# Cross-attention and feed-forward block: units of 128 tokens, scores computed once, one order of work per engine

**Profile.** The page is one execution under the profiler, slowest core; times in us unless marked ns, Lnnn a source line. Parts: engine busy times, 40 slices in busy tenths (PEclk is TensorE's granted clock), DMA queues, the critical chain, the costliest instruction groups (busy, mean ns, idle before and its releaser), DMA issues.

```text
span 213.0 us, 2764 instructions; the slowest of 8 cores (200.5 to 213.0 us)
## 1 busy us (share of the span) xinstructions
PE 168.4 (79%) x1028; PEld 118.0 (55%) x1028; DVE 92.9 (44%) x197; ACT 76.4 (36%) x152; POOL 57.3 (27%) x58
## 2 busy tenths in 40 slices
PE   0028969999999789999995775999989998985122
PEld 0018959876776643467794674675855354634010
DVE  1238933423053933018765568211434010439831
ACT  3135694354843434266451210343122232013021
POOL 8125207212280399500132121000000000012651
PEclk9999997999999965579999669555599555556655
DMA  6994039400000000000000000000000000000011
GB/s 162 231 313 119 0 114 298 134 3 3 0 3 0 0 0 3 2 0 0 3 0 0 3 0 0 0 0 0 3 0 2 0 3 2 0 0 0 0 48 50
DMA packets 6509, 7.98 MB, mean 37 GB/s; under 512 B 608, under 2 KB 4832, under 8 KB 6496
## 3 DMA queue, kind: packets, MB, share of 16 engines
q1 hardware_dynamic: 5936, 7.24, 11.2%
q10 hardware_dynamic: 560, 0.56, 1.6%
HBM read 7.28 MB, written 0.52 MB: 37 GB/s over the span
## 4 chain that ended last, share of the span: by engine, by line
PE 69%; DVE 12%; ACT 6%; DMA 4%; issue 2%; POOL 2%; POOLq 1%; SPq 0%; DVEq 0%; ACTq 0%
PE bank L417 8%; PE bank L426 6%; PE bank L441 5%; PE bank L315 4%; PE bank L468 4%; DMA raw_a<-in_wq 4%; PE bank L480 4%; PE bank L317 4%; PE bank L316 4%; PE bank L499 4%; ACT kbd L631 3%; PE bank L389 3%; PE bank L442 3%; DVE xn L872 3%; PE row_bank L315 2%
## 5 line engine op out<-in xcount | busy, mean ns | idle before, releaser
L688 ACT ACTIVATE pT<-bank 77x512 f32<-77x512 f32 x32 | 18.0, 589 | 37.3 <-PE bank L417 32.9
L1039 POOL TENSOR_TENSOR ve<-mv,eps_s 128x2 f32<-128x2 f32 x8 | 2.9, 358 | 96.1 <-DVE mv L866 96.0
L417 PE MATMUL bank<-maxT,pick 32*77 32x256 f32 x64 | 20.8, 428 | 0.0
L902 DVE RECIPROCAL qb<-bank 128x256 f32<-128x256 f32 x4 | 7.0, 1758 | 28.9 <-PE bank L468 28.9
L879 DVE TENSOR_REDUCE rowmax<-bank 128x6 f32<-128x462 f32 (+1 forms) x24 | 12.9, 578 | 14.9 <-PE bank L404 8.7
L366 PE MATMUL bank<-columns_s,xn 128*128 128x128 f32 x24 | 5.2, 354 | 16.6 <-DVE xn L872 16.5
L417 PEld LDWEIGHTS bank<-maxT,pick 32*77 32x77 f32 x64 | 8.5, 174 | 17.2 <-issue 17.2
L914 DVE TENSOR_TENSOR average<-bank,average 128x512 f32<-128x512 f32 (+1 forms) x12 | 7.2, 600 | 19.1 <-ACT average L712 19.1
L315 PE MATMUL bank<-xT_lo,Wq_hi 128*128 128x256 f32 x40 | 13.8, 344 | 1.5 <-DVE xT_lo L851 1.5
L315 PE MATMUL row_bank<-Wo_lo,attT_hi 128*128 128x256 f32 x40 | 13.7, 343 | 1.5 <-issue 1.5
L932 DVE SCALAR_TENSOR_TENSOR attT_lo<-average,columns_s,attT_hi 128x256 fp32r<-128x256 f32 x20 | 10.4, 554 | 9.3 <-ACT attT_hi L722 9.1
(11 more groups left out here) (146 smaller groups left out, 396.9 us busy)
## 6 DMA issues: line engine op xcount, KB each, us to landing
raw_a<-in_wq SPq DMA_DIRECT2D x2, 512.0 KB, 7.6
raw_b<-in_wk SPq DMA_DIRECT2D x2, 512.0 KB, 11.2
raw_c<-in_wv SPq DMA_DIRECT2D x2, 512.0 KB, 12.8
raw_d<-in_wo SPq DMA_DIRECT2D x1, 1024.0 KB, 6.4
x<-in_x SPq DMA_DIRECT2D x2, 256.0 KB, 7.5
out_x<-x SPq DMA_DIRECT2D x2, 256.0 KB, 2.2
rows_s<-in_rows ACTq DMA_DIRECT2D x1, 384.5 KB, 8.4
trig_s<-in_trig SPq DMA_DIRECT2D x1, 260.0 KB, 7.7
```

The source lines that it names most:

```text
L417: return nc.tensor.matmul(o, pick[rows, h:h + 1].to_broadcast([MAXROWS, KEYS]), maxT[b][rows, :], start=False, stop=stop)
L688: nc.scalar.activation(to, o[0:KEYS, :].rearrange("p (h t) -> p h t", h=2), ACT.Exp, scale=float((D0, D1)[layer]) ** -0.5).then_inc(taken, 1)
```

**Old kernel.**

| | before |
|---|---|
| time, three runs | 214.32, 215.81, 217.62 us (median 215.81) |
| span of the profiled execution, slowest core | 213.0 us; its time is given by that span alone |
| spans of the eight cores | 200.5 to 213.0 us |
| PE busy, instructions | 168.4 us (79%), 1028 |
| DVE busy, instructions | 92.9 us (44%), 197 |
| ACT busy, instructions | 76.4 us (36%), 152 |
| POOL busy, instructions | 57.3 us (27%), 58 |
| the chain that ended last | PE 69%, DVE 12%, ACT 6%, DMA 4% |
| granted TensorE clock, slowest core | 0.783 of full speed on average |

**Reference program.**

```python
x = x + L0_xattn(layernorm(x), ctx)    # 16 heads of 64: q, k, v of width 1024, Wo back to 256
x = x + L0_ffn(layernorm(x))           # real(ifft(fft(x) @ w)) + bias: one folded 256x256 matrix
x = x + L1_xattn(layernorm(x), ctx)    # 16 heads of 16
x = x + L1_ffn(layernorm(x))           # rows scaled to 448, rounded to fp8, times an fp8 256x256 weight

# attention, both layers
scores = einsum('qhd,khd->hqk', q, k) / sqrt(D)
out = einsum('hqk,khd->qhd', softmax(scores, axis=k), v)   # then @ Wo.T
```

**Patch.** The work is now staged by unit of 128 tokens, four units a core, and each engine has its own hand-written list of steps; every step has its own semaphore, and each PE step names the PSUM banks that it fills. The scores are computed once, with tokens on partitions, eight heads at a time into two banks. VectorE takes the row maxima and subtracts them on the way from PSUM into the buffer `S`; ScalarE takes the exponentials of eight heads in one instruction in place; VectorE sums them, inverts the sums, and VectorE or GpSimd multiplies the rows by the inverses. TensorE then transposes each head's block, and ScalarE or VectorE copies four blocks at a time into `pT`. The value product follows. Gone are the second score product, the transposed maxima, the matmuls that subtract them, the sums by matmul and the spread inverses. The products of keys, values, layer 1's queries and output and the Fourier map use one plain float32 product in place of three fp32r ones; layer 0's queries and output keep three. Layer 0's value bias is added to the values. Weights are loaded straight to their own buffers.

The steps of unit 1 (`u`), e.g. `max0.1.0`, read: step, unit (sequence for `q0`, `v0`, `v1`, `kexp`), part. An `@` gives the banks. The list `DIRECT` is empty, so its branches are not taken. The core of the diff:

```diff
-CH = 6
-CHUNKS = [(h, min(CH, HEADS - h)) for h in range(0, HEADS, CH)]
-QUADS = HEADS // 4
+UNITS = BATCHES * TT
 ...
+TENSOR = """
+vbias.0.0@0 vbias.0.1@1 turn0.0.0@0 turn0.1.0@1 q0.0.0@2 k0.0.0@3 k0.0.1@2 k0.0.2@3 k0.0.3@2 q0.0.3@3 q0.0.1@2 q0.0.2@3
+rows0.0.0@45 v0.0.0@2 rows0.0.1@67 v0.0.1@3 turn0.2.0@2 fold_sums.0.3@0 fold_sums.0.1@1 k1.0.0@3 v1.0.0@4 T0.0.1@5 T0.0.0@0
+fold_sums.0.2@1 fold_sums.0.0@0 o0.0.0@5 T0.0.2@4 T0.0.3@6 fold_map.0.1@7 out0.0.0@1 o0.0.1@0 fold_map.0.0@3 turn0.3.0@2
 ...
+VECTOR = """
+stats0.0.0 aggr0.0.0 stats0.1.0 aggr0.1.0 norm0.0.0 norm0.1.0 x_lo.0.0 x_lo.1.0 wq_lo.0.3 qcopy0.0.0 kcopy0.0.1 stats0.2.0
+aggr0.2.0 stats0.3.0 aggr0.3.0 norm0.2.0 norm0.3.0 qcopy0.0.3 qcopy0.0.1 max0.0.0 less0.0.0 wo_lo.0.0 vcopy0.0.0 sum0.0.0
+max0.0.1 vcopy0.0.1 less0.0.1 inv0.0.0 decode.0.0 scale0.0.0 sum0.0.1 x_lo.2.0 inv0.0.1 decode.0.1 wo_lo.0.1 pcopy0.0.1
+decode.0.2 v1copy.0.0 decode.0.3 halves_a.0.1 decode.0.4 att_lo.0.0 pcopy0.0.3 decode.0.5 halves_a.0.0 decode.0.6 decode.0.7
+decode.0.8 decode.0.9 att_lo.0.1 decode.0.10 wf.0.0 decode.0.11 v1copy.1.0 add0.0.0 x_lo.3.0 stats1.0.0 max0.1.1 aggr1.0.0
+max0.1.0 less0.1.1 norm1.0.0 qcopy0.1.0 sum0.1.1 less0.1.0 inv0.1.1 scale0.1.1 sum0.1.0 add1.0.0 inv0.1.0 stats2.0.0 scale0.1.0
 ...
+SCALAR = """
+idb.0.0 vbcopy.0.0 wq_hi.0.0 vbcopy.0.1 x_hi.0.0 wq_hi.0.1 wq_hi.0.2 x_hi.1.0 wq_hi.0.3 kcopy0.0.0 kcopy0.0.2 kcopy0.0.3
+qcopy0.0.2 wo_hi.0.0 wo_hi.0.1 exp0.0.0 x_hi.2.0 minus_a.0.1 exp0.0.1 minus_a.0.0 kcopy1.0.0 pcopy0.0.0 att_hi.0.0 pcopy0.0.2
+minus_b.0.0 att_hi.0.1 x_hi.3.0 exp0.1.1 qcopy0.1.2 xcopy1.0.0 exp0.1.0 qcopy0.1.3 pcopy0.1.2 pcopy0.1.0 pcopy0.1.1 exp0.2.1
 ...
+GPSIMD = """
+mask4.0.0 rstd0.0.0 rstd0.1.0 wq_lo.0.0 wq_lo.0.1 wq_lo.0.2 rstd0.2.0 rstd0.3.0 bias0.2.0 bias0.0.0 bias0.3.0 bias0.1.0 kexp.1.0
+scale0.0.1 kexp.0.0 rstd1.0.0 bias1.0.0 rstd2.0.0 scale0.2.1 scale1.0.0 scale1.0.1 scale0.2.0 rstd1.1.0 bias1.1.0 rstd3.0.0
 ...
+DIRECT = ()
 ...
+class Queue:
+    def __init__(self, engine):
+        self.engine, self.seen = engine, {}
+
+    def wait_ge(self, semaphore, value):
+        if self.seen.get(semaphore.name, 0) < value:
+            self.engine.wait_ge(semaphore, value)
+            self.seen[semaphore.name] = value
 ...
+        Wq0, Wo0 = split("Wq0", [P, EK, HD0]), split("Wo0", [P, PAIRS, E])
+        Wk0, Wv0 = sb("Wk0", [P, EK, HD0]), sb("Wv0", [P, EK, HD0])
+        Wq1, Wk1, Wv1 = (sb(n, [P, EK, HD1]) for n in ("Wq1", "Wk1", "Wv1"))
+        Wo1, Wf, W8 = sb("Wo1", [P, GROUPS, E]), sb("Wf", [P, EK, E]), sb("W8", [P, EK, E], BF16)
 ...
+        S = each("S", [P, HEADS, KEYS])
+        pT = [sb(f"pT_{u}", [P, HEADS // 4, 4 * P]) for u in range(UNITS)]
 ...
+        pair = [stack.enter_context(nc.psum_tensor(f"pair{j}", [P, 1024], F32)) for j in range(4)]
 ...
-                def less_maximum(o, b, h, rows, stop):
-                    return nc.tensor.matmul(o, pick[rows, h:h + 1].to_broadcast([MAXROWS, KEYS]), maxT[b][rows, :],
-                                            start=False, stop=stop)
 ...
-                def sums(layer, b):
-                    for i in range(QUADS):
-                        exps_taken(f"st{layer}", b, i)
-                    pe.wait_ge(zeroed, 1)
-                    o, full = open_bank(f"sums{layer}", b)
-                    for i in range(QUADS):
-                        for j in range(4):
-                            last = nc.tensor.matmul(o[cols(j, MAXROWS), 0:TOKENS], quad_ones[:, QUADS - 1 - i:QUADS - 1 - i + MAXROWS],
-                                                    pT[place("pT", str(layer), b, i) % PT][:, j, :],
-                                                    start=(i == 0), stop=(i == QUADS - 1), skip_group_check=True)
-                    last.then_inc(full, 1)
 ...
+                def keys0(i):
+                    pe.wait_ge(ctx_loaded, 16)
+                    pe.wait_ge(wk0_loaded[i], 16)
+                    o = open_bank("k0", 0, i)
+                    for j in range(2):
+                        for k in range(EK):
+                            last = nc.tensor.matmul(o[:, cols(j, CTX)], Wk0[:, k, cols(2 * i + j)], ctx[:, k, :], start=(k == 0), stop=(k == EK - 1))
+                    last.then_inc(signal("k0", 0, i), 1)
 ...
+                def rows0(u, h):
+                    b, t = divmod(u, TT)
+                    for i in (2 * h, 2 * h + 1):
+                        pe.wait_ge(*done("qcopy0", b, i))
+                        pe.wait_ge(*done("kcopy0", 0, i))
+                    open_bank("rows0", u, h)
+                    o = both_banks("rows0", u, h)
+                    for j in range(4):
+                        for s in range(2):
+                            last = nc.tensor.matmul(o[:, s, j, :], q0s[b][HALF[s], 4 * h + j, cols(t)],
+                                                    k0s[HALF[s], 4 * h + j, b * KP:b * KP + KEYS], start=True, stop=True)
+                    last.then_inc(signal("rows0", u, h), 1)
 ...
+                def rows1(u, g):
+                    b = u // TT
+                    pe.wait_ge(*done("qcopy1", u))
+                    pe.wait_ge(*done("kexp", b))
+                    open_bank("rows1", u, g)
+                    o = both_banks("rows1", u, g)
+                    for s in range(2):
+                        last = nc.tensor.matmul(o[:, s], q1s[u][HALF[s], g, :], kbd1[b][HALF[s], g, :, :], start=True, stop=True)
+                    last.then_inc(signal("rows1", u, g), 1)
 ...
+                def turn_heads(layer, u, i):
+                    pe.wait_ge(*done(f"scale{layer}", u, i // 2))
+                    o = open_bank(f"T{layer}", u, i)
+                    for j in range(4):
+                        last = nc.tensor.transpose(o[0:KEYS, cols(j)], S[u][:, 4 * i + j, :], idf[:])
+                    last.then_inc(signal(f"T{layer}", u, i), 1)
 ...
+                def o0(u, h):
+                    b = u // TT
+                    for i in (2 * h, 2 * h + 1):
+                        pe.wait_ge(*done("pcopy0", u, i))
+                    pe.wait_ge(*done("vcopy0", b, h))
+                    o = open_bank("o0", u, h)
+                    for j in range(4):
+                        for s in range(2):
+                            head = 8 * h + 2 * j + s
+                            last = nc.tensor.matmul(o[cols(s, D0), cols(j)], v0s[:, b, cols(head, D0)], pT[u][0:KEYS, head // 4, cols(head % 4)],
+                                                    start=True, stop=True)
+                    last.then_inc(signal("o0", u, h), 1)
 ...
+                def out0(u, h):
+                    pe.wait_ge(*done("att_lo", u, h))
+                    pe.wait_ge(*done("wo_lo", 0, h))
+                    o = open_bank("out0", u) if h == 0 else bank_of("out0", u)
+                    for j in range(4):
+                        last = split_product(o[:, 0:E], parts(att[u % 2][h], ALLP, j), parts(Wo0, ALLP, 4 * h + j),
+                                             h == 0 and j == 0, h == 1 and j == 3)
+                    last.then_inc(signal("out0", u, h), 1)
 ...
+                def out1(u):
+                    pe.wait_ge(wo1_loaded, 16)
+                    pe.wait_ge(*done("att1", u))
+                    o = open_bank("out1", u)
+                    for g in range(GROUPS):
+                        last = nc.tensor.matmul(o[:, 0:E], att1[u][:, g, :], Wo1[:, g, :], start=(g == 0), stop=(g == GROUPS - 1))
+                    last.then_inc(signal("out1", u), 1)
 ...
+            def heads_copy(q, name, layer, u, i):
+                if layer == 0 and u == 2:
+                    q.wait_ge(*done("decode", 0, DECODE_STEPS - 1))
+                q.wait_ge(*done(f"T{layer}", u, i))
+                copied(name, pT[u][0:KEYS, i, :], bank_of(f"T{layer}", u, i)[0:KEYS, :]).then_inc(signal(f"pcopy{layer}", u, i), 1)
 ...
+                def exps(layer, u, h):
+                    act.wait_ge(*done(f"less{layer}", u, h))
+                    scale = float((D0, D1)[layer]) ** -0.5
+                    if (layer, u, h) in DIRECT:
+                        o = both_banks(f"rows{layer}", u, h)
+                        for s in range(2):
+                            for j in range(4):
+                                head, n = 8 * h + (2 * j + s if layer == 0 else 4 * s + j), 8 * h + 4 * s + j
+                                last = nc.scalar.activation(S[u][:, head, :], o[:, s, j, :], ACT.Exp, bias=rowmax[u][:, n:n + 1], scale=scale,
+                                                            accum_out=sums[u][:, head:head + 1])
                     else:
+                        eight = S[u][:, cols(h, 8), :].rearrange("p h k -> p (h k)")
+                        last = nc.scalar.activation(eight, eight, ACT.Exp, scale=scale)
+                    last.then_inc(signal(f"exp{layer}", u, h), 1)
 ...
+            def normalise(q, ops, layer, u, h):
+                q.wait_ge(*done(f"inv{layer}", u, h))
+                eight = S[u][:, cols(h, 8), :]
```

(160 more changed lines are left out.)

1334 lines of the change are left out of this document (543 added, 791 removed), and 19 rows, old and new, of the table ORDER.

**Predicted.** The prediction took TensorE to bound the kernel before and VectorE after the change: 15 us start + 108 us VectorE + 23 us tail and waits = 146 us, range 130 to 166.

**After the run.** New time over old: 0.6425, so faster.

The changed kernel takes 137.43 us (136.88 to 138.28, 4 runs), the kernel before 215.06 us beside it. The ratio is 0.6425, 95% interval 0.6338 to 0.6513, so it is 36% faster; it is formed from the undisturbed executions alone, as some executions of any kernel run in a slower state, and so it is not quite the quotient of the two medians. The profiled execution took 137.15 us, with spans of 133.0 to 135.0 us on the eight cores.

A forecast was written before the change was run, and what follows sets the result against it.

The forecast's parts named there:

- VectorE becomes the busiest engine and sets the sum: Whole kernel after the change: VectorE rises from 93 to about 105 to 110 us and becomes the busiest engine.
- the three passes over 16 blocks: On VectorE: maximum, subtraction and sum over blocks of 616 elements, about 800 ns each, 38 us in all.
- TensorE comes to 85 us: TensorE's busy time after the change: roughly 168 - 71 - 40 + 28 = 85 us.
- 70.6 us: On TensorE: second score products and products that subtract maxima or form sums go, all said to be on the chain.
- 40 us more: On TensorE: single float32 products, half-sized layer 1 score rows and no shifts or spreads remove 40 us, by estimate.
- The transposes of the heads: Added on TensorE: 128 transposes, sized by the 217 ns each of the earlier 24, about 28 us.
- Perhaps 100 us at a lower granted clock: TensorE's busy time after the change, if the granted clock is lower: perhaps 100 us in place of 85.
- 15 us to start, 20 to 25 us for the tail and the waits: Around VectorE's main work: 15 us for loads and first queries, 20 to 25 us for last units' chain and cross-engine waits.
- The strongest way to lose: Half-sized units and fixed lists make engines wait, VectorE busy only half the time: about 222 us; slower given 0.04.
- The price of 222 us: The kernel's time if VectorE were busy only half of the time: about 222 us.

**Why the prediction was right, and which of its steps were not.**

The prediction was 146 us with a range of 130 to 166; the time is 137.43 us. The direction and the range held, but partly by luck: the sum ran over the wrong engine, and came out near because VectorE (103.3 us busy) happens to be almost as busy as TensorE (112.1 us), with about as much idle time beside it as was forecast.

**The main cause of the gain** is less work on TensorE, and with it less time at the half clock; an order that leaves TensorE idle for half as long comes second. TensorE bounded the kernel before (79% busy, 69% of the chain) and bounds it now (83%, 71% on the longest core), and three things shorten its time, by the spans of 213.0 and 135.0 us. It has some 25 us less work, counted at full clock (an estimate: busy time times granted clock): scores are computed once, nothing is subtracted, summed or spread by matmul, and fewer products are split in three. It loses 31 us less to the half clock. And it stands idle for 22 us less. That the work matters was shown by putting it back: with products in the size of the second scores and of the subtraction of maxima put back into the changed kernel it took 197.5 us, 60 us more, of which some 38 us are the products themselves.

**The half clock hangs on the work and on the waits.** In that run the clock went to 0.50 about the end of an idle stretch of 2.9 us and stayed there for 45 us of full work, and with that stretch filled by 15 useless products the time fell from 197.5 to 175.3 us. So a wait can set the half clock off. But waits alone don't account for it. The kernel before without its subtraction matmuls lost 23 us less to the half clock while TensorE stood idle for 7 us more, and the new instructions in one common order for all engines lost 19 us less with the idle time as before. Why the work itself bears on the clock was not isolated. The Trainium skill, "TensorE: Matmul & The Clock Gate", section "What's actually happening", says that the default state is throttled and that activity releases it; the filled stretch, at a clock of 1.00, agrees. The 45 us at 0.50 with TensorE busy all the time do not: there activity by TensorE's busy time did not bring the clock back, and the measurement decides.

**Two parts of the change.** With the new instructions in one common order for all engines (and two late loads moved ahead) the kernel took 170.1 us: 45 us of the gain come with the instructions. The lists per engine and units that run apart bring 33 us more. TensorE was idle for 45.8 us in the common order, as long as before the change (44.6 us), and for 22.9 us with the lists. This is the split for the one common order that was tried. How much of the 45 us is due to scores computed once, and how much to single float32 products, was not separated.

**"VectorE becomes the busiest engine and sets the sum": wrong.** Its size was about right, 105 to 110 us forecast, 103.3 measured on the longest core; the three passes over 16 blocks cost 3 x 12.4 = 37.2 us, 38 forecast. But TensorE was busier, with 112.1 us. With VectorE's sums over 77 keys cut to sums over 4, VectorE worked 7.5 us less and the kernel took 135.05 us, only 2.4 us less. The sum of the prediction ran over the wrong engine.

**"TensorE comes to 85 us": wrong, 112.1 measured.** The step took 70.6 us for the second scores, the subtractions and the sums, all called part of the chain, and 40 us more by an estimate without a row off the 168.4 us of the engine. The 70.6 us are busy times of groups, and matmuls of different lines overlap: the matmul groups of the kernel before add up to 253.6 us, while the engine was busy for 168.4. After the change the groups add up to 151.7 us. So by groups 102 us went, more than the 83 us net that were forecast, and by the engine only 56 us. The page before showed the difference. Its chain, where no time counts twice, gives the five lines (L417, L426, L441, L442, L468) 26% of 213 us, 55 us and not 70.6:

```profile
PE bank L417 8%; PE bank L426 6%; PE bank L441 5%; PE bank L315 4%; PE bank L468 4%; DMA raw_a<-in_wq 4%; PE bank L480 4%; PE bank L317 4%; PE bank L316 4%; PE bank L499 4%; ACT kbd L631 3%; PE bank L389 3%; PE bank L442 3%; DVE xn L872 3%; PE row_bank L315 2%
```

At full clock the whole change takes only about 25 us off. The transposes of the heads were over-sized, which leads the other way: 28 us by 217 ns each, 18.8 us measured, 147 ns each. The 217 ns came from the transposes of the normalised rows, which come a few at a time; those 24 still cost 5.0 us, 208 ns each, after the change, while those of the heads come 4 to 16 in a row.

**"Perhaps 100 us at a lower granted clock": the wrong way.** The mean clock of the slowest core rose from 0.783 to 0.927, and by the estimate above that is worth 31 us, more than the work itself. That the clock matters could be read from the kernel before: its cores ran the same program with spans from 200.5 us at a clock of 0.854 to 213.0 us at 0.783. Without its subtraction matmuls, which had been busy for 20.8 us, the kernel before took 34.5 us less.

**"15 us to start, 20 to 25 us for the tail and the waits": about right in size, for an engine that doesn't bound.** The prediction added 38 us to VectorE's time; the span is 32 us longer than VectorE's busy time. The forecast was 6 us too high there and 5 us too high on VectorE, 11 us against the span of 135.0 us; the time itself is 2.4 us longer than the span, which leaves the 8.6 us between forecast and result.

**The strongest way to lose, VectorE busy only half of the time behind fixed lists, did not come, but its mechanism is real.** Fixed lists do make an engine wait for a late step: in the common order the same instructions took 170 to 181 us, and in the slowest of these runs VectorE was busy for 58% of the span (104.9 of 179.3 us). Even that stays well under the kernel before (215.1 us). The price of 222 us that was set on this way does not come out of the forecast's own 108 us, twice which is 216.

**What to carry to other kernels.**

Busy times of groups that alternate on TensorE must not be subtracted from the engine's busy time; take the step from one product to the next at a known clock, and count work as busy time times granted clock. Ask of every wait of TensorE what clock follows it: filling one wait of 2.9 us gave back 22 us in one kernel here, while in another the half clock behind the same wait lasted only 3 to 7 us. The trace tells which of the two it is. When work moves from TensorE to VectorE, set up the sum for both engines before naming the one that bounds.

**What the runs showed of the hardware.**

The length of the half clock differs from core to core. In the run with the products of the second scores and of the subtraction put back into the changed kernel, cores 0 and 5 had spans of 184.2 and 182.8 us at clocks of 0.895 and 0.885, the other six 192.9 to 195.2 us at 0.824 to 0.840, with the same instructions. In the changed kernel the clock also fell to 0.50 behind a pause of 2.9 us, at 108 us of the span of core 4, and was back at 1.00 by 112 us:

```profile
108.00:110.00 2.00, 1.99 (x9) 1.26 (x8) 0.97 (x3) 1.25 (x4) 2.00 (x2) 0.50 0.00 0
112.00:114.00 2.00, 2.00 (x31) 1.26 (x32) 1.88 (x5) 2.00 (x5) 0.00 (x0) 1.00 0.00 0
```

Behind the long fall, in the run with the products put back, it stayed down for 45 us.

The same pause does not always bring the fall, and not every fall has a pause just ahead of it. In the kernel before, TensorE waits 1.9 us for the split maxima. On core 2 that wait ends at 75.3 us, and the clock was at 0.50 from 76 to 93 us; on core 0 it ends at 77.3 us, and the clock stayed at 1.00. Between 164 and 165 us core 2 fell to 0.50 again, after more than 5 us in which TensorE had been busy without a pause. Core 2 first, then core 0:

```profile
72.00:76.00 4.00, 2.11 (x12) 1.08 (x12) 3.04 (x5) 1.25 (x3) 3.36 (x3) 1.00 0.00 0
76.00:80.00 4.00, 4.00 (x20) 1.67 (x16) 1.15 (x2) 1.50 (x4) 3.92 (x4) 0.50 0.00 0
160.00:164.00 4.00, 4.00 (x26) 1.99 (x18) 2.53 (x3) 1.19 (x2) 0.00 (x0) 1.00 0.01 2
164.00:168.00 4.00, 4.00 (x25) 1.68 (x24) 0.00 (x0) 0.00 (x0) 0.00 (x0) 0.59 0.00 0
```
```profile
76.00:80.00 4.00, 2.75 (x20) 1.42 (x22) 1.26 (x3) 1.16 (x3) 3.84 (x4) 1.00 0.00 0
80.00:84.00 4.00, 4.00 (x30) 1.61 (x30) 2.73 (x3) 2.77 (x6) 4.00 (x4) 1.00 0.02 4
```

What decides when the clock falls and how soon it comes back was not isolated.

All eight cores working densely did not by itself lower the clock: from 30 to 120 us of the run with products put back, TensorE was busy for 89.2 to 89.8 of 90 us on each of the eight cores, at a clock of 1.00 on all of them.
